# RWKV-6 attention beside a top-1 mixture of experts: leaves of 32 steps in place of 64 in the decay-weighted score matrix

## The chip, the cores and the metric

The kernel runs on one core of one Trainium2 chip. The metric is the device time of one execution in microseconds (us); the median of three runs is shown for the kernel before.

## What is computed

The input `x` has 4 sequences of 1024 tokens with 256 channels (4096 tokens). It is normalised, and two branches read it; the output is `x` plus both.

```
xn = layernorm(x)
# attention (RWKV-6), 4 heads of 64 channels
x_last = shift(xn); h = tanh((xn + (x_last - xn)*miu_x) @ A); miu = h @ Bp + lam      # 5 mixtures
w = td_miu + tanh(w_in @ tdA) @ tdB;  k = k_in @ Wk.T * exp(min(w,0));  v = v_in @ Wv.T
r = r_in @ Wr.T;  g = tanh(g_in @ Wg1) @ Wg2
y_t[i] = sum_j r_t[j] * (S[i,j] + u[j]*k_t[j]*v_t[i]);   S[i,j] <- S[i,j]*exp(w_t[j]) + k_t[j]*v_t[i]
attention = (groupnorm(y)*gamma + beta) * g @ Wo.T
# experts: each token goes to the expert (of 8) with the largest softmax(xn @ Wr + br)
ffn = max_prob * (relu(xn @ W1[e] + b1[e]) @ W2[e] + b2[e])
out = x + attention + ffn
```

## The kernel before, in words

**Chunks.** Time is cut into 8 chunks (`NCH`) of 128 steps, and the 4 sequences into two units `u` of two sequences (`UB`). One pair (u, c) is a unit of work with number q = 2c + u, 16 in all. Tokens are also sorted by expert into 39 tiles of 128 (`FT`), of which five go with each chunk. The order of work is written out by hand for each engine: TensorE (PE), VectorE (DVE), ScalarE (ACT), GpSimd (POOL) and SyncE (SP) each have a program, and semaphores join them. After a setup (to about 120 us), a loop over `c` interleaves the units: while unit (0, c) reads out its state, unit (1, c) builds its scores, and the projections of chunk c + 1 and the experts' matmuls are put between. Chunk 7 and the final sums (loads of `at_d` and `ys_d`, stores of `out`) stand behind the loop.

**The scores.** Within a chunk each head needs a 128 x 128 matrix of r_t times k_s times the decay between s and t, for s < t, and a diagonal with the bonus u. The decay is put in by doubling. `LEVELS = [0, 1, 2, 4, 8, 16, 32]` with `LEAF = 64`: the chunk is cut into leaves of 64 steps. `level(u, c, li)` of PE (L401 to L425) multiplies, in each leaf, all keys of the leaf by those queries that stand in the second half of a block of 2B steps. It loops over 2 channel groups, 2 sequences, 2 leaves and 2 heads: 16 matmuls of fp32 with 64 rows (channels of a head), 64 columns of weights (keys) and 32 moving columns (64 at level 0), each put at its own tile position of the array, one of four (row 0 or 64, column 0 or 64). The trace shows each such fp32 matmul as two weight loads and two matmuls. `level` of DVE (L903 to L920) then copies by a mask (`copy_predicated`) those pairs that belong to the level from PSUM (`pairs`, tensor LL) into `AP_`, 8 groups of 32 elements per partition (64 at level 0). `grow(u, c, B, i)` of DVE (L922 to L938) multiplies the queries of the second halves and the keys of the first halves by the decays, three tensor_tensor instructions, before the next level.

**The last block.** `block(u, c)` of PE (L427 to L438) multiplies the first 64 keys by the last 64 queries: 8 matmuls 64 x 64 on two tile positions. `block` of ACT (L1260 to L1265) copies it from PSUM into the score matrix `AT`, and `spread` of ACT (L1267 to L1272) copies the leaves from `AP_` onto the diagonal of `AT`, one activation for each leaf. After it, `bonus` (L1250) of ACT makes `Ku`, which level 0 of the next unit needs, `read_out` of PE (L450) uses `AT`, and `gated`, `gated_back` and `output` end the unit with the gate.

**What sets the order around the change.** `pairs` is one buffer: a level's matmuls wait until DVE has copied the level before (semaphore `a`), and level 0 of the next unit until ACT has copied the block (`big`). `lev` counts the groups of PE, `NPAIR = NLEV + 1` in a unit. `grow(u, c, 64)` waits for the block's matmuls. PE runs, for unit (1, c): level 5, gate_down, down, tokens, level 6, hidden, gated_back, block, output. ACT runs tokens, gated_back, block, spread, bonus, hidden there.

Of the kernel before, what the change touches and what calls it, by code (L numbers as in the profile page):

```python
# [11 lines left out]
ACT = mybir.ActivationFunctionType  # L12
AX = mybir.AxisListType

P = 128
NB, T, C = 4, 1024, 256
TOK = NB * T
CC = C // P
HEAD = 64
H2 = P // HEAD  # L20
# [7 lines left out]
GROUPS = CC * H2  # L28
EPS_LN = 1e-5
EPS_GN = 1e-5 * GROUPS  # L30
LEAF = 64
LEVELS = [0, 1, 2, 4, 8, 16, 32]
UB = NB // 2
UN = UB * P
NU = 2 * NCH
# [18 lines left out]
CHUNK_TOT = sum(COLS // B for B in (1, 2, 4, 8, 16, 32, 64))  # L54

NLEV = len(LEVELS)
NPAIR = NLEV + 1

LSTEP = 512 // (CC * UB)
NGROW = 7  # L60
# [17 lines left out]
def program(nc, io):  # L78
    with ExitStack() as ctx:
# [194 lines left out]
        def tensor_program(pe):  # L274
# [47 lines left out]
            def mixed(u, c, n):  # L322
                q = seq(u, c)
                if n == 0:
                    pe.wait_ge(s[f"cr{u}"], CRN * (c + 1))
                    if q > 1:
                        pe.wait_ge(s["r"], q)
                        if q == 2:
                            pe.wait_ge(s["tg"], 1)
                    elif q:  # L330
                        pe.wait_ge(s["step"], 9)
                elif n == 1:
                    if q > 1:
                        pe.wait_ge(s["tg"], q)
                elif n == 2:
                    pe.wait_ge(s["m"], nth(u, c, 1))
                elif n == 3:
                    pe.wait_ge(s["d"], q + 1)
                else:
                    pe.wait_ge(s["m"], nth(u, c, 3))  # L340
                bk = bank(u, c, f"m{n}")
                for cc in range(CC):
                    i1 = pe.matmul(bk[:, cc * UN:(cc + 1) * UN], bst[:, n, cc * P:(cc + 1) * P], cd[:, u, n, :].bitcast(F32R), start=True, stop=True)  # L343
                i1.then_inc(s["mm"])
# [56 lines left out]
            def level(u, c, li):  # L401
                q = seq(u, c)
                if li == 0:
                    pe.wait_ge(s["ku"], q + 1)
                    pe.wait_ge(s["r"], q + 1)
                    if q:
                        pe.wait_ge(s["big"], q)
                else:
                    pe.wait_ge(s["a"], NLEV * q + li)
                    if li > 1:  # L410
                        pe.wait_ge(s["gr"], NGROW * q + li - 1)
                keys = Ku if li == 0 else K[:, u]
                for cc in range(CC):
                    for b in range(UB):
                        for k in range(P // LEAF):
                            at = slice(LEAF * k, LEAF * (k + 1))
                            for h in range(H2):
                                rows = slice(HEAD * h, HEAD * (h + 1))
                                now = R[rows, u, cc, b, at]
                                if li:  # L420
                                    B = LEVELS[li]
                                    now = now.rearrange("p (n h t) -> p n h t", h=2, t=B)[:, :, 1, :]
                                i1 = pe.matmul(pairs[at, (h * CC + cc) * UB + b, 0:LEAF if li == 0 else LEAF // 2], keys[rows, cc, b, at], now,  # L423
                                               start=True, stop=True, tile_position=(HEAD * h, LEAF * k))
                i1.then_inc(s["lev"])  # L425

            def block(u, c):  # L427

                q = seq(u, c)
                pe.wait_ge(s["gr"], NGROW * q + 6)  # L430
                pe.wait_ge(s["a"], NLEV * (q + 1))
                for cc in range(CC):
                    for b in range(UB):
                        for h in range(H2):
                            rows = slice(HEAD * h, HEAD * (h + 1))
                            i1 = pe.matmul(pairs[0:LEAF, (h * CC + cc) * UB + b, 0:LEAF], K[rows, u, cc, b, 0:LEAF],  # L436
                                           R[rows, u, cc, b, LEAF:P], start=True, stop=True, tile_position=(HEAD * h, 0))
                i1.then_inc(s["lev"])  # L438

            def key_back(u, c):  # L440
# [145 lines left out]
            level(0, 0, 3)  # L586
            level(0, 0, 4)
            level(0, 0, 5)
            level(0, 0, 6)
            block(0, 0)  # L590
            for c in range(NCH - 1):
                f = FPT * c
                mixed(0, c + 1, 0)
# [27 lines left out]
                gate_down(0, c + 1)  # L621
                down(f + 1)
                tokens(f + 2)
                level(1, c, 6)
                hidden(f + 2)
                gated_back(0, c)
                block(1, c)
                output(0, c)
                mixed(1, c + 1, 0)
                mixed(1, c + 1, 1)  # L630
# [26 lines left out]
                level(0, c + 1, 5)  # L657
                hidden_back(f + 4)
                gate_down(1, c + 1)
                level(0, c + 1, 6)  # L660
                down(f + 4)
                gated_back(1, c)
                block(0, c + 1)
                output(1, c)
            c, f = NCH - 1, FPT * (NCH - 1)
            key_back(0, c)
# [22 lines left out]
            level(1, c, 5)  # L689
            down(f + 2)  # L690
            tokens(f + 3)
            level(1, c, 6)
            hidden(f + 3)
            block(1, c)
            hidden_back(f + 3)
            key_back(1, c)
            read_out(1, c, 0)
# [8 lines left out]
        def vector_program(dve):  # L706
# [215 lines left out]
            def grow(u, c, B, i):  # L922
                q = seq(u, c)
                if B == 1:
                    dve.wait_ge(s["d"], q + 1)
                else:
                    dve.wait_ge(s["gr"], NGROW * q + i)
                if B == LEAF:
                    dve.wait_ge(s["lev"], NPAIR * (q + 1))
                if B == 64 and q > 1:  # L930
                    dve.wait_ge(s["S_dec"], q - 1)
                n = COLS // (2 * B)
                tt = totals(u, B).rearrange("p (n h) -> p n h", h=2)
                r2 = flat4(R[:, u]).rearrange("p (n h t) -> p n h t", h=2, t=B)[:, :, 1, :]
                k2 = flat4(K[:, u]).rearrange("p (n h t) -> p n h t", h=2, t=B)[:, :, 0, :]
                dve.tensor_tensor(r2, r2, bcast(tt[:, :, 0], B), ALU.mult)  # L936
                dve.tensor_tensor(k2, k2, bcast(tt[:, :, 1], B), ALU.mult)  # L937
                dve.tensor_tensor(totals(u, 2 * B), tt[:, :, 0], tt[:, :, 1], ALU.mult).then_inc(s["gr"])  # L938
# [133 lines left out]
            levels(0, 0, 1)  # L1072
            mixed(1, 0, 4)
            added(1, 0, 4)
            levels(0, 0, 2, 3, 4, 5, 6)
            grow(0, 0, 64, 6)
            for c in range(NCH - 1):
                f = FPT * c
# [22 lines left out]
                grow(1, c, 16, 4)  # L1101
                normed(0, c)
                expert_out(f + 1)
                levels(1, c, 6)
                gated(0, c)
                grow(1, c, 64, 6)
                out(0, c)
# [22 lines left out]
                level(0, c + 1, 5)  # L1130
                grow(0, c + 1, 16, 4)
                normed(1, c)
                levels(0, c + 1, 6)
                gated(1, c)
                grow(0, c + 1, 64, 6)
                expert_out(f + 4)
# [16 lines left out]
            out(0, c)  # L1153
            levels(1, c, 5)
            expert_out(f + 2)
            levels(1, c, 6)
            grow(1, c, 64, 6)
            decay_state(1, c)
            add_state(1, c)
# [17 lines left out]
        def scalar_program(act):  # L1177
# [79 lines left out]
                                        ACT.Copy, scale=cvec(UU, cc))  # L1257
                i1.then_inc(s["ku"])

            def block(u, c):  # L1260
                q = seq(u, c)
                act.wait_ge(s["lev"], NPAIR * (q + 1))
                if q > 1:
                    act.wait_ge(s["y"], q - 1)
                act.activation(AT[0:LEAF, u, :, :, :, LEAF:P].rearrange("p h c b n -> p (h c b) n"), pairs[0:LEAF, :, 0:LEAF], ACT.Copy).then_inc(s["big"])  # L1265

            def spread(u, c):  # L1267
                act.wait_ge(s["a"], NLEV * (seq(u, c) + 1))
# [82 lines left out]
            receptance(1, 0)  # L1351
            gate_down(0, 0)
            gate_down(1, 0)
            block(0, 0)
            act.wait_ge(s["z_pool"], 4)
            spread(0, 0)
            act.wait_ge(s["ex"], 1)
            for c in range(NCH - 1):
                f = FPT * c
                bonus(1, c)  # L1360
                tokens(f)
                decay_down(0, c + 1)
                key_back(0, c)
                decay(0, c + 1)
                hidden(f)
                squares(0, c)
                rectified(f)
                tokens(f + 1)
                value(0, c + 1)
                hidden(f + 1)  # L1370
                receptance(0, c + 1)
                rectified(f + 1)
                gate_down(0, c + 1)
                tokens(f + 2)
                if c == 0:
                    act.wait_ge(s["z_pool"], 5)
                gated_back(0, c)
                block(1, c)
                spread(1, c)
                bonus(0, c + 1)  # L1380
                hidden(f + 2)
                key_back(1, c)
                rectified(f + 2)
                decay_down(1, c + 1)
                decay(1, c + 1)
                tokens(f + 3)
                squares(1, c)
                hidden(f + 3)
                value(1, c + 1)
                rectified(f + 3)  # L1390
                tokens(f + 4)
                receptance(1, c + 1)
                hidden(f + 4)
                rectified(f + 4)
                gate_down(1, c + 1)
                gated_back(1, c)
                block(0, c + 1)
                spread(0, c + 1)
            c, f = NCH - 1, FPT * (NCH - 1)
            bonus(1, c)  # L1400
# [10 lines left out]
            hidden(f + 2)  # L1411
            rectified(f + 2)
            tokens(f + 3)
            hidden(f + 3)
            block(1, c)
            spread(1, c)
            rectified(f + 3)
            key_back(1, c)
# [252 lines left out]
```

## Time and profile before

| | |
|---|---|
| median of 3 runs | 771.65 us (765.67 to 775.11) |
| the profiled execution | 771.65 us, span from first to last instruction 770.3 us |
| mean granted TensorE clock | 0.936 of 2.4 GHz |
| PE / PEld busy | 655.0 us (85%) / 482.5 us (63%) |
| DVE / ACT / POOL busy | 456.5 us (59%) / 233.2 us (30%) / 169.8 us (22%) |

PE is the TensorE's matmuls, PEld its weight loads, which lie beside matmuls. A group of instructions is named by its line, engine, operation and output<-input. The profile was taken from one execution; ends of matmuls are modelled.

### The profile page before, as it was taken

The page shows a single profiled execution, that of the slowest core. Times are in us where ns is not written, and L with a number is a line of the kernel's source. Part 1 is how long each engine was busy: PE and PEld are TensorE (multiplying, and loading weights), DVE is VectorE, ACT ScalarE, POOL GpSimd, SP SyncE. Part 2 cuts the span into 40 slices and gives each one's busy share as a digit, 9 for nine tenths or more (in the row PEclk, how much of TensorE's full clock was granted, in tenths as well). Part 3 has the DMA queues.
Part 4 walks back from the last instruction along what each step waited for, and adds up shares of the span by engine and source line. Part 5 has one row for each costly group of instructions (what it writes and reads, how often), then busy time and mean ns, then how long its engine had stood idle before and what let it go on. Part 6 is the DMA issues. An engine that isn't in the chain of part 4 may idle for free. (4 is left out here: it accounts for less than half of the span.)

```text
span 770.3 us, 18489 instructions
## 1 busy us (share of the span) xinstructions
PE 655.0 (85%) x7266; PEld 482.5 (63%) x7266; DVE 456.5 (59%) x1130; ACT 233.2 (30%) x540; POOL 169.8 (22%) x155
## 2 busy tenths in 40 slices
PE   0897489699989998999899989998999899987830
PEld 0786277476757675767576757676767676664620
DVE  2784865457566756575667566746664666545316
ACT  0584011124232423242324232423242323232300
POOL 2120002013141314131413131323132313232010
PEclk9998569599999999999999999999999999999955
DMA  8677816503022301330223012302231221111089
GB/s 258 189 200 222 256 61 227 110 23 83 22 63 63 84 26 56 66 84 22 67 59 83 29 61 58 84 28 65 55 84 33 62 52 50 35 57 31 26 283 351
DMA packets 73335, 72.52 MB, mean 94 GB/s; under 512 B 6401, under 2 KB 66530, under 8 KB 73250
## 3 DMA queue, kind: packets, MB, share of 16 engines
q1 hardware_dynamic: 67490, 59.25, 27.2%
q0 software_dynamic: 3744, 10.23, 4.2%
q10 hardware_dynamic: 2016, 1.87, 0.9%
q8 instruction: 59, 0.97, 0.5%
q14 instruction: 26, 0.21, 0.1%
HBM read 48.91 MB, written 22.41 MB: 93 GB/s over the span
## 5 line engine op out<-in xcount | busy, mean ns | idle before, releaser
L1451 POOL DMA_INDIRECT ys_d<-ys,dst_row x39 | 39.9, 1023 | 347.3 <-DVE ys L1005 346.1
L920 DVE COPY_PREDICATED AP_<-msk,LL 128x256 f32<-128x256 uint32 x96 | 51.2, 533 | 66.2 <-PE LL L423 54.2
L423 PEld LDWEIGHTS LL<-R,K 64*64 64x64 f32 x3072 | 55.2, 137 | 46.0 <-issue 26.2
L526 PE MATMUL PS<-w,xsT 128*128 x156 | 78.6, 628 | 1.7 <-ACT xsT L1301 1.7
L540 PE MATMUL PS<-w,hsT 128*128 x312 | 77.1, 390 | 1.9 <-ACT hsT L1315 1.9
L423 PE MATMUL LL<-R,K 64*64 64x32 f32 x3072 | 65.4, 224 | 11.9 <-DVE D L938 10.7
L885 DVE SCALAR_TENSOR_TENSOR mix<-PS,vec,ba 128x256 f32<-128x256 f32 x150 | 65.3, 477 | 13.3 <-PE PS L343 12.3
L936 DVE TENSOR_TENSOR R<-R,D 128x256 f32<-128x256 f32 x112 | 51.0, 455 | 25.1 <-issue 20.9
L540 PEld LDWEIGHTS PS<-w,hsT 128*128 128x128 f32 x312 | 56.1, 190 | 15.1 <-issue 8.7
L937 DVE TENSOR_TENSOR K<-K,D 128x256 f32<-128x256 f32 x112 | 54.1, 483 | 0.0
L893 DVE TENSOR_TENSOR mix<-mix,xnT 128x512 f32<-128x512 f32 x75 | 52.0, 693 | 2.6
L1315 ACT ACTIVATE hsT<-PS,b1c 128x128 f32<-128x128 f32 x156 | 44.4, 373 | 11.0 <-PE PS L532 11.0
L343 PE MATMUL PS<-cd,bst 128*128 128x256 f32 x160 | 40.7, 347 | 6.3 <-DMA cd<-cdl_d 4.1
L526 PEld LDWEIGHTS PS<-w,xsT 128*128 128x128 f32 x156 | 28.6, 196 | 25.7 <-issue 24.4
L1445 POOL DMA_INDIRECT xs<-xn_d,src_row x39 | 38.3, 982 | 26.7 <-PE PS L515 15.9
L1435 POOL TENSOR_TENSOR gn<-gn,small 128x8 f32<-128x8 f32 x16 | 26.8, 1673 | 73.3 <-DVE gn L973 73.3
L1005 DVE TENSOR_TENSOR ys<-PS,b2t 128x256 f32<-128x256 f32 x39 | 16.5, 422 | 43.8 <-PE PS L540 43.7
L501 PE MATMUL YB<-wo,sq 128*128 128x256 f32 x128 | 35.1, 422 | 1.8 <-ACT sq L1293 0.7
L465 PE MATMUL YB<-V,AT 128*128 128x64 f32 x256 | 35.6, 262 | 0.0
L1308 ACT ACTIVATE hs<-PS 128x512 f32<-128x512 f32 x39 | 23.1, 593 | 40.4 <-PE PS L526 40.4
L343 PEld LDWEIGHTS PS<-cd,bst 128*128 128x128 f32 x160 | 26.3, 203 | 13.2 <-issue 5.4
L1301 ACT ACTIVATE xsT<-PS 128x256 f32<-128x256 f32 x39 | 14.9, 381 | 63.6 <-PE PS L515 63.6
(164 smaller groups left out, 1167.5 us busy)
## 6 DMA issues: line engine op xcount, KB each, us to landing
w<-in_W SPq DMA_DIRECT2D x16, 512.0 KB, 8.1
cd<-cdh_d SPq DMA_DIRECT2D x32, 160.0 KB, 4.6
cd<-cdl_d SPq DMA_DIRECT2D x32, 160.0 KB, 4.8
b2t<-in_b SPq DMA_DIRECT2D x39, 128.0 KB
w<-in_x SPq DMA_DIRECT2D x8, 512.0 KB, 13.2
xn_d<-w SPq DMA_DIRECT2D x8, 512.0 KB
res<-in_x SPq DMA_DIRECT2D x16, 256.0 KB, 3.0
w<-ys_d SPq DMA_DIRECT2D x4, 1024.0 KB, 9.5
```

The costliest lines, as they stand in the source:

```text
L343: i1 = pe.matmul(bk[:, cc * UN:(cc + 1) * UN], bst[:, n, cc * P:(cc + 1) * P], cd[:, u, n, :].bitcast(F32R), start=True, stop=True)
L423: i1 = pe.matmul(pairs[at, (h * CC + cc) * UB + b, 0:LEAF if li == 0 else LEAF // 2], keys[rows, cc, b, at], now, start=True, stop=True, t ...
L526: i1 = pe.matmul(FB[:, :], xsT[:, cc, :], w1[:, bass.ds(number[f] * (CC * HID) + cc * HID, HID)], start=(cc == 0), stop=(cc == 1))
L540: i1 = pe.matmul(FB[:, 0:C], hsT[:, k, :], w2[:, bass.ds(number[f] * (HC * C) + k * C, C)], start=(k == 0), stop=(k == HC - 1))
L885: i1 = dve.scalar_tensor_tensor(mixed_in(u, c, n, cc), bk[:, cc * UN:(cc + 1) * UN], cvec(LAM + CC * n, cc), steps(u, c)[:, cc, :, :].rear ...
L893: dve.tensor_tensor(buf, buf, xunit(u, c, 1), ALU.add).then_inc(s["x"])
L920: dve.copy_predicated(to, m, pairs[:, :, 0:LEAF // 2].rearrange("p g (n t) -> p g n t", t=B)).then_inc(s["a"])
L936: dve.tensor_tensor(r2, r2, bcast(tt[:, :, 0], B), ALU.mult)
L937: dve.tensor_tensor(k2, k2, bcast(tt[:, :, 1], B), ALU.mult)
L1315: i1 = act.activation(hsT[:, k, :], FA[:, k * P:(k + 1) * P], ACT.Relu, bias=b1c[:, bass.ds(number[f] * HC + k, 1)])
L1445: pool.indirect_dma_start(xs[:, f % 2, :], None, xn_d, bass.IndirectOffsetOnAxis(src_row[:, f:f + 1], 0)).then_inc(s[f"xs{f % 2}"], 16)
L1451: pool.indirect_dma_start(ys_d, bass.IndirectOffsetOnAxis(dst_row[:, f:f + 1], 0), ys[:, f % 2, :], None).then_inc(s[f"ys{f % 2}"], 16)
```

## The change

The leaf becomes 32 steps. There are six levels in place of seven, each with 32 matmuls (four leaves, eight tile positions of 64 rows x 32 columns, 32 columns of weights, 16 moving columns; 32 at level 0), and `copy_predicated` and the mask shrink with the leaf. The pairs between neighbouring leaves, which were level 6, are now a second call of `block`, with B = 32 (16 matmuls with 32 columns of weights and 32 moving columns on four tile positions), and ACT instead of DVE copies them, by two activations; the block with B = 64 waits for these. `spread` becomes four activations of 32 partitions x 256. `grow(32)` waits for the matmuls of the block of 32. One wait (`tg` at q = 2) is left out.

```diff
-LEAF = 64
-LEVELS = [0, 1, 2, 4, 8, 16, 32]
+LEAF = 32
+LEVELS = [0, 1, 2, 4, 8, 16]
...
-NPAIR = NLEV + 1
+NPAIR = NLEV + 2
...
                     if q > 1:
                         pe.wait_ge(s["r"], q)
-                        if q == 2:
-                            pe.wait_ge(s["tg"], 1)
...
                     if q:
-                        pe.wait_ge(s["big"], q)
+                        pe.wait_ge(s["big"], 2 * q)
...
-            def block(u, c):
-
-                q = seq(u, c)
-                pe.wait_ge(s["gr"], NGROW * q + 6)
-                pe.wait_ge(s["a"], NLEV * (q + 1))
+            def block(u, c, B):
+                q = seq(u, c)
+                if B == 32:
+                    pe.wait_ge(s["gr"], NGROW * q + 5)
+                    pe.wait_ge(s["a"], NLEV * (q + 1))
+                else:
+                    pe.wait_ge(s["gr"], NGROW * q + 6)
+                    pe.wait_ge(s["big"], 2 * q + 1)
                 for cc in range(CC):
                     for b in range(UB):
-                        for h in range(H2):
-                            rows = slice(HEAD * h, HEAD * (h + 1))
-                            i1 = pe.matmul(pairs[0:LEAF, (h * CC + cc) * UB + b, 0:LEAF], K[rows, u, cc, b, 0:LEAF],
-                                           R[rows, u, cc, b, LEAF:P], start=True, stop=True, tile_position=(HEAD * h, 0))
+                        for s0 in range(0, P, 2 * B):
+                            for h in range(H2):
+                                rows = slice(HEAD * h, HEAD * (h + 1))
+                                i1 = pe.matmul(pairs[s0:s0 + B, (h * CC + cc) * UB + b, 0:B], K[rows, u, cc, b, s0:s0 + B],
+                                               R[rows, u, cc, b, s0 + B:s0 + 2 * B], start=True, stop=True, tile_position=(HEAD * h, s0))
...
-                level(1, c, 6)
+                block(1, c, 32)
                 hidden(f + 2)
                 gated_back(0, c)
-                block(1, c)
+                block(1, c, 64)
...
-                if B == LEAF:
-                    dve.wait_ge(s["lev"], NPAIR * (q + 1))
+                if B >= 32:
+                    dve.wait_ge(s["lev"], NPAIR * q + NLEV + (1 if B == 32 else 2))
...
-                levels(1, c, 6)
+                grow(1, c, 32, 5)
                 gated(0, c)
                 grow(1, c, 64, 6)
...
-            def block(u, c):
-                q = seq(u, c)
-                act.wait_ge(s["lev"], NPAIR * (q + 1))
+            def block(u, c, B):
+                q = seq(u, c)
+                act.wait_ge(s["lev"], NPAIR * q + NLEV + (1 if B == 32 else 2))
                 if q > 1:
                     act.wait_ge(s["y"], q - 1)
-                act.activation(AT[0:LEAF, u, :, :, :, LEAF:P].rearrange("p h c b n -> p (h c b) n"), pairs[0:LEAF, :, 0:LEAF], ACT.Copy).then_inc(s["big"])
+                for s0 in range(0, P, 2 * B):
+                    i1 = act.activation(AT[s0:s0 + B, u, :, :, :, s0 + B:s0 + 2 * B].rearrange("p h c b n -> p (h c b) n"),
+                                        pairs[s0:s0 + B, :, 0:B], ACT.Copy)
+                i1.then_inc(s["big"])
...
                 tokens(f + 2)
...
+                block(1, c, 32)
                 gated_back(0, c)
-                block(1, c)
+                block(1, c, 64)
```

The same is done for unit (0, c + 1) in the loop (ACT: behind `gate_down`), ahead of the loop (both blocks in a row, behind level 5) and behind it.

## Rows read from the trace of the kernel before

**Rows 1.** The page: busy time, share of the span, instructions of each engine; granted clock.
```profile
PE 655.0 (85%) x7266; PEld 482.5 (63%) x7266; DVE 456.5 (59%) x1130; ACT 233.2 (30%) x540; POOL 169.8 (22%) x155
...
PEclk9998569599999999999999999999999999999955
```
**Rows 2.** Busy time by stretch: PE, PEld, DVE, ACT, POOL, clock, DMA share, GB/s.
```profile
394.00:462.00 68.00, 64.51 (x682) 45.63 (x684) 41.10 (x100) 21.50 (x52) 20.46 (x18) 1.00 0.18 55
```
**Rows 3.** Waits over the whole span: us in total, times, longest.
```profile
DVE AP_ L920 <- PE LL L423: 54.2, 36, 3.7
...
PE LL L423 <- DVE D L938: 10.7, 19, 1.4
```
**Rows 4.** Waits of PE's matmuls from 190 to 700 us.
```profile
PE YB L494 <- DVE z L992: 10.0, 7, 1.5
...
PE LL L423 <- ACT Ku L1256: 3.8, 6, 0.8
```
**Rows 5.** Groups by line and shape: busy us, mean ns of one, idle before, releaser.
```profile
L423 PEld LDWEIGHTS LL<-R,K 64*64 64x64 f32 x3072 | 55.2, 137 | 46.0 <-issue 26.2 <-DVE AP_ L920 14.6 <-DVE AP_ L913 2.6
...
L920 DVE COPY_PREDICATED AP_<-msk,LL 128x256 f32<-128x256 uint32 x96 | 51.2, 533 | 66.2 <-PE LL L423 54.2 <-remote 10.7
...
L465 PEld LDWEIGHTS YB<-V,AT 128*128 128x128 f32 x256 | 33.7, 192 | 0.0
...
L1271 ACT ACTIVATE AT<-AP_ 64x512 f32<-64x512 f32 x32 | 19.9, 622 | 0.2
...
L1301 ACT ACTIVATE xsT<-PS 128x256 f32<-128x256 f32 x39 | 14.9, 381 | 63.6 <-PE PS L515 63.6
L1256 ACT ACTIVATE Ku<-K,vec 128x256 f32<-128x256 f32 x32 | 14.5, 500 | 3.7 <-DVE K L901 3.4
...
L913 DVE COPY_PREDICATED AP_<-msk,LL 128x512 f32<-128x512 uint32 x16 | 11.6, 726 | 34.7 <-PE LL L423 34.7
...
L938 DVE TENSOR_TENSOR D<-D 128x256 f32<-128x256 f32 x16 | 6.7, 419 | 0.0
...
L938 DVE TENSOR_TENSOR D<-D 128x128 f32<-128x128 f32 x16 | 4.5, 284 | 0.0
```
**Rows 6.** Weight loads of 64 and of 32 columns: ns min/median/max.
```profile
L423 PEld LDWEIGHTS LL<-R,K x3072: 129/135/228, 126.8 to 719.5; 64*64 64x64 f32 x192
...
L303 PEld LDWEIGHTS YB<-D,tg x640: 106/110/178, 30.2 to 72.2; 128*32 128x32 f32 x160
```
**Rows 7.** Timeline, weight loads on four tiles, two tiles, the whole array.
```profile
410.97 0.56 PEld L423 LDWEIGHTS LL<-R,K 64*64 64x64 f32 x32 [0.17 <-issue]
...
414.14 0.54 PEld L436 LDWEIGHTS LL<-R,K 64*64 64x64 f32 x16 [0.17 <-issue]
...
422.16 0.53 PEld L465 LDWEIGHTS YB<-V,AT 128*128 128x128 f32 x4
```
**Rows 8.** Timeline, the first four loads of that level alone.
```profile
410.97 0.15 PEld L423 LDWEIGHTS LL<-R,K 64*64 64x64 f32 x4 [0.17 <-issue]
```
**Rows 9.** Timeline, the end of unit 1's gate in one period.
```profile
373.84 1.33 POOL L1458 TENSOR_TENSOR yn<-yn,gab 128x512 f32<-128x512 f32 x1
373.97 1.49 DVE L937 TENSOR_TENSOR K<-K,D 128x256 f32<-128x256 f32 x1
...
375.45 0.68 DVE L992 TENSOR_TENSOR z<-yn,YB 128x512 f32<-128x512 f32 x1
376.18 0.42 PEld L494 LDWEIGHTS YB<-con,z 128*128 128x128 f32 x4 [1.85 <-DVE z L992]
```
**Rows 10.** Timeline, ScalarE from `spread` to `Ku` of the next unit.
```profile
415.96 1.26 ACT L1271 ACTIVATE AT<-AP_ 64x512 f32<-64x512 f32 x2
...
417.25 0.91 ACT L1256 ACTIVATE Ku<-K,vec 128x256 f32<-128x256 f32 x2
...
418.20 0.56 PEld L423 LDWEIGHTS LL<-R,Ku 64*64 64x64 f32 x32 [1.05 <-ACT Ku L1256]
```
**Rows 11.** Timeline, two levels in a row ahead of the loop, at half clock.
```profile
136.99 0.98 PEld L423 LDWEIGHTS LL<-R,K 64*64 64x64 f32 x32 [1.51 <-DVE AP_ L920]
...
138.16 0.43 DVE L920 COPY_PREDICATED AP_<-msk,LL 128x256 f32<-128x256 uint32 x1 [1.28 <-PE LL L423]
...
139.46 0.97 PEld L423 LDWEIGHTS LL<-R,K 64*64 64x64 f32 x32 [1.50 <-DVE AP_ L920]
```

More of the change, by code:

```diff
@@ L588, in tensor_program @@
             level(0, 0, 5)
-            level(0, 0, 6)
-            block(0, 0)
+            block(0, 0, 32)
+            block(0, 0, 64)
             for c in range(NCH - 1):
@@ L659, in tensor_program @@
                 gate_down(1, c + 1)
-                level(0, c + 1, 6)
+                block(0, c + 1, 32)
                 down(f + 4)
                 gated_back(1, c)
-                block(0, c + 1)
+                block(0, c + 1, 64)
                 output(1, c)
@@ L691, in tensor_program @@
             tokens(f + 3)
-            level(1, c, 6)
+            block(1, c, 32)
             hidden(f + 3)
-            block(1, c)
+            block(1, c, 64)
             hidden_back(f + 3)
@@ L1074, in vector_program @@
             added(1, 0, 4)
-            levels(0, 0, 2, 3, 4, 5, 6)
+            levels(0, 0, 2, 3, 4, 5)
+            grow(0, 0, 32, 5)
             grow(0, 0, 64, 6)
@@ L1132, in vector_program @@
                 normed(1, c)
-                levels(0, c + 1, 6)
+                grow(0, c + 1, 32, 5)
                 gated(1, c)
@@ L1155, in vector_program @@
             expert_out(f + 2)
-            levels(1, c, 6)
+            grow(1, c, 32, 5)
             grow(1, c, 64, 6)
@@ L1353, in scalar_program @@
             gate_down(1, 0)
-            block(0, 0)
+            block(0, 0, 32)
+            block(0, 0, 64)
             act.wait_ge(s["z_pool"], 4)
@@ L1376, in scalar_program @@
                     act.wait_ge(s["z_pool"], 5)
+                block(1, c, 32)
                 gated_back(0, c)
-                block(1, c)
+                block(1, c, 64)
                 spread(1, c)
@@ L1395, in scalar_program @@
                 gate_down(1, c + 1)
+                block(0, c + 1, 32)
                 gated_back(1, c)
-                block(0, c + 1)
+                block(0, c + 1, 64)
                 spread(0, c + 1)
@@ L1413, in scalar_program @@
             tokens(f + 3)
+            block(1, c, 32)
             hidden(f + 3)
-            block(1, c)
+            block(1, c, 64)
             spread(1, c)
```

## The prediction

> **What bounds the kernel now.** I read the page first: PE is busy for 655 us of the 770.3 us span, DVE for 456.5, ACT for 233.2, and the clock is at full speed in the loop and lower at both ends [rows 1]. Then the busy time by stretch, which says where this share comes from: in a stretch of 68 us in the middle of the loop PE is busy for 64.5, at the clock 1.00, while DVE has 41.1 and ACT 21.5 [rows 2]. So in the loop, some 530 us, PE's order of work is the bound, and an edit counts by what it does to PE's own time and to the few waits of PE. The waits say it from the other side: DVE stands 54.2 us in 36 waits for PE's levels, while PE's largest wait for this chain is 10.7 us in 19 times, for DVE's `grow` [rows 3]. In the loop PE waits 10.0 us for `z` and 3.8 us for `Ku` [rows 4]. Less work on DVE can therefore give back only a part of 10 to 20 us; the question is what twice as many small matmuls cost PE.
>
> **The forecast's base.** The profiled execution took 771.65 us, which is also the median; the span is 770.3, and 1.35 us lie around it. The sum is made against 771.65.
>
> **PE, levels.** A level is now 32 weight loads (two for each of 16 fp32 matmuls) over four tile positions and takes 0.56 us in weight loads; the block is 16 loads over two positions and takes 0.54; on the whole array four loads take 0.53 [rows 7]. With the time of one load taken off (0.135 us for 64 columns [rows 6], 0.19 for 128 [rows 5]), the loads follow each other after (0.56 - 0.135)/31 = 13.7 ns, (0.54 - 0.135)/15 = 27 ns and (0.53 - 0.19)/3 = 113 ns. Times the positions that work side by side this is 55, 54 and 113 ns: each position has a pace of its own, about 0.85 ns for each column of weights, whether 32 or 64 columns move, and positions add up. After the change a level is 64 loads with 32 columns over eight positions. A load of 32 columns takes 110 ns in this trace, 25 less than one of 64 [rows 6]; so a position's pace would be 55 - 27 = 28 to 31 ns, and eight of them give 3.5 to 4 ns for each load. The level would take 63 x 4 + 110 = 0.36 us, against 0.56. That is the best case. The nearest row for how fast one load can follow another is the start of a level: four loads in 0.15 us, (0.15 - 0.129)/3 = 7 ns [rows 8]. If 7 ns is a floor, the level takes 63 x 7 + 110 = 0.55 us, as now. If neither holds, and the average pace of today (13.7 ns) is what PE can take of such pairs, it takes 63 x 13.7 + 110 = 0.97 us. I take 0.41, nearer to the first, because the pace of a position is what all three rows obey and four loads at a start need not be at a floor. 96 levels (six in 16 units) times 0.15 is 14.4 us; bounds 96 x 0.20 = 19 us gained and 96 x 0.41 = 39 us lost. Of a gain not all counts: in each period of the loop about 2 to 3 of 12 levels lie in a stretch that ends in a wait of PE for something else (`z`, `Ku`), so three quarters are on the path: 10.8 us.
>
> **PE, the pairs of neighbouring leaves.** Level 6 (0.56 us) becomes a block of 32 loads with 32 columns over four positions: 31 x 8 + 110 = 0.36 us. 16 x 0.20 x 0.75 = 2.4 us gained; between 0 and 3.2.
>
> **DVE, copies.** The copy of a level takes 0.43 us where the pairs lie in runs of 4 and more steps [rows 11]; the mean over all is 533 ns, since at B = 1 and 2 it is longer, and level 0 takes 726 for 512 elements [rows 5]. What half the elements save is seen on a neighbour: 128x256 in 419 ns, 128x128 in 284 [rows 5], so 0.14 us for the short ones and up to 0.28 for B = 1, 2 and level 0; and the copy of level 6 goes. That is about 0.28 + 2 x 0.28 + 3 x 0.14 + 0.43 = 1.7 us in a unit, 27 us of DVE's busy time. On the path it counts only where PE waits for the chain: 19 waits [rows 3] x 0.14 = 2.7 us; between 0 and 5. The best place to see it is ahead of the loop, where levels follow each other without cover: one round takes 2.47 us, of which PE has 1.17 up to the copy [rows 11].
>
> **The wait for `z`.** PE stands 1.45 to 1.6 us in each period for unit 1's `z`. Here `grow(32)` (L937) and POOL's affine (L1458) run side by side to 375.2 and 375.46, and `z` starts at 375.45 [rows 9]. Without the copy `grow` is done earlier, but `z` still needs POOL's result at 375.2. Seven periods times 0.2 us is 1.4 us; between 0 and 3, as unit 0's `z` may gain up to 0.4 us too, most of it behind PE's own matmuls.
>
> **ACT.** The block of 32 adds two activations of 256 elements from PSUM; it stands ahead of `gated_back`, where ACT waits for PE anyway, and PE has `hidden` or `down` and `gated_back` before it needs `big`. So I cost it at nothing; if that cover is gone, it is 2 x 0.38 us (`xsT`'s copy of the same size [rows 5]). `spread` becomes four activations with 256 elements in place of two with 512. Two copies took 1.26 us with 512 elements, and two `Ku` activations with 256 took 0.91 [rows 10]: four are 1.7 to 1.8 us, 0.5 more. Behind them on ACT's queue stands `bonus`, and PE waited 1.05 us for its `Ku` [rows 10]. `z` and PE's block come about 0.2 earlier there, so 0.3 us in each of seven periods is lost: 2.1 us; between 0 and 5. `big` now comes from the second call, and PE's block of 64 waits for the first. Ahead of the loop nothing is put between the two, and PE stands there for one ACT copy, 0.8 us once, while `grow(32)` runs. The dropped wait on `tg`, the smaller mask and the longer program of PE cost nothing that a row shows.
>
> **Sum.** -10.8 - 2.4 - 2.7 - 1.4 + 2.1 = -15.2 us, so 771.65 - 15.2 = 756.4 us (2.0% less). With the bounds of these terms in the case in which a position keeps its own pace: 748 to 764.
>
> A rule speaks against this change. The Trainium skill, "TensorEngine Tiling (Array Packing)", section "Instruction Overhead", says that each matmul has some 60 cycles of overhead, so that one free column costs as much as 60, and that a tiling factor shouldn't be taken from a dimension that is small already. The moving side goes from 32 to 16 columns here. The trace agrees in that 32 and 64 moving columns have one pace (0.56 us for 32 loads, 0.54 for 16 [rows 7]); whether the overhead is one for each position or one for the whole queue decides between my sum and the slower rival below.
>
> **Rivals.**
> (a) *A floor of 7 ns between loads.* For it: the four loads of rows 8, and that the clock of the array has no part in it. Then a level stays at 0.55 us, the block of 32 takes 0.36, and what is left is -2.4 - 2.7 - 1.4 + 2.1 = -4.4, with some 4 us more ahead of the loop and behind it, where the array runs at half clock and a level took 0.98 us [rows 11]: 763 us, within 2%.
> (b) *Slower: PE's queue takes a pair of load and matmul only every 13.7 ns, whatever the position.* Place: all 96 levels; price 0.97 - 0.56 = 0.41 us each, 39 us; it decides from 9.5 ns for a pair on (where the level is 0.15 us longer and eats the rest of the gain). For it: 13.7 ns is the fastest mean pace of loads that the trace has over a whole level. Against it: one load followed another after 7 ns, and the pace halves with two positions, so that it is the position that is seen. 39 - 8 = +31: 803 us.
> (c) *ScalarE becomes the wait.* The copies by ACT add up to 0.76 + 0.5 us in a unit; if PE's block of 64 and `Ku` both end up behind an expert's activations, 15 x 1.26 = 19 us come back, and 771.65 - 17.3 + 19 is 773 us. Against it: ACT is busy for 21.5 of 68 us [rows 2].
> (d) *The edit moves work from an engine that isn't the bound, and PE's gain is eaten by its other waits.* DVE loses 27 us, PE nothing: 768 us. I put it together with (a) as "no change".
> (e) *More than forecast*: a level at 0.36 us, nearly all of it on the path, and the lockstep chains at both ends shorter by 0.3 us in each of some ten rounds: 742 us.
>
> **How the numbers follow.** My case has 0.47, (a) with (d) 0.23, (c) 0.08, (b) 0.14, (e) 0.08. The time is that of my case, 756.4 us. The range goes from 741 to 785 us: it takes in (e), my case, (a), (c), and the part of (b) with a pace just over the point from which it decides. 2% is 15.4 us, about what a measurement of this kernel can tell from no change; so faster by over 2% means below 756.2, which is half of my case, all of (e) and a little of the rest: 0.40. Slower by over 2% is above 787: (b) and a small part of (c), 0.16. Within 2% is the rest, 0.44.
>
> **What would show it.** Right, if the group of weight loads at L423 lasts 0.36 to 0.45 us for 64 loads in the loop's timeline, PE's busy time falls although it has some 3000 more matmuls, DVE's falls by 25 to 30 us with copies of 0.30 us, and the waits of PE for `Ku` grow by 0.2 to 0.4 us. Rival (a) shows as 0.55 us for a level; (b) as 0.9 or more and PE's busy time above 680; (c) as waits of PE at the block of 64 for ACT. I am wrong as a whole if levels take longer than now, or if they are shorter and the end doesn't move, because `z` through POOL holds every period.

## The result, and the profile after

The changed kernel takes 793.61 us (median of 4 runs, 788.18 to 794.72), the kernel before 771.58 in the same comparison: a ratio of 1.030 (1.025 to 1.035). It is 3% slower, where 2% faster was forecast, and the time lies outside the range. The page of its profiled execution, busy time, share and instructions by engine, then the granted clock and the packets of instructions:

```profile
span 793.6 us, 24695 instructions
PE 669.2 (84%) x10338; PEld 496.1 (63%) x10338; DVE 432.7 (55%) x1114; ACT 250.8 (32%) x604; POOL 171.2 (22%) x155
...
PEclk9997568698999999999999999999999999999965
...
q8 instruction: 83, 1.36, 0.7%
```

Beside [rows 1], DVE fell by 23.8 us, near the 27 of the forecast, and the mean clock of the profiled executions is nearly the same (0.932 after, 0.936 before). PE, which was to fall, rose by 14.2 us, and the span by 23.3: some 9 us are new idle time of PE. The middle of the loop looks hardly different from [rows 2], but with far more instructions (columns as there):

```profile
402.00:472.00 70.00, 65.65 (x1022) 47.86 (x1021) 39.24 (x103) 24.11 (x63) 19.57 (x17) 1.00 0.14 40
```

The waits of PE from 190 to 715 us (us in total, times, longest) name the new one:

```profile
PE LL L421 <- issue: 13.5, 30, 0.5
PE LL L421 <- ACT Ku L1259: 6.7, 7, 1.0
PE YB L496 <- DVE z L994: 5.5, 7, 0.8
```

`Ku` grew from 3.8 to 6.7 us and `z` fell from 10.0 to 5.5 [rows 4]. The first line has no partner: PE stands 30 times in front of a matmul of a level and waits for nothing that the profile shows. The groups by shape, with idle time and releasers at the end:

```profile
L421 PE MATMUL LL<-R,K 64*32 64x16 f32 x5120 | 67.0, 187 | 24.4 <-issue 19.4 <-DVE D L940 4.3
...
L421 PEld LDWEIGHTS LL<-R,K 64*32 64x32 f32 x5120 | 55.8, 107 | 54.4 <-issue 47.4 <-DVE AP_ L922 3.6
...
L922 DVE COPY_PREDICATED AP_<-msk,LL 128x128 f32<-128x128 uint32 x80 | 28.4, 355 | 91.4 <-PE LL L421 89.5
L1277 ACT ACTIVATE AT<-AP_ 32x256 f32<-32x256 f32 x64 | 26.2, 410 | 0.6
L1269 ACT ACTIVATE AT<-LL 32x256 f32<-32x256 f32 x32 | 11.9, 371 | 9.6 <-PE LL L438 9.4
```

Against [rows 3, 5]: the copies became short, and DVE's wait for levels grew from 54.2 to 89.5 us although there are fewer of them. The timeline shows both what a level costs and where the idle time is. Weight loads of one level in the loop, its first 33 and last 31 loads each alone, and the block of 32:

```profile
449.29 0.63 PEld L421 LDWEIGHTS LL<-R,K 64*32 64x32 f32 x64 [0.33 <-issue]
...
449.29 0.24 PEld L421 LDWEIGHTS LL<-R,K 64*32 64x32 f32 x33 [0.33 <-issue]
449.52 0.40 PEld L421 LDWEIGHTS LL<-R,K 64*32 64x32 f32 x31
...
424.80 0.34 PEld L438 LDWEIGHTS LL<-R,K 64*32 64x32 f32 x32 [0.17 <-issue]
```

A load takes 107 ns, so the first 33 follow each other at (0.24 - 0.107)/32 = 4.2 ns, which is near the forecast's pace of a position. The next one starts 0.1 us later, and the last 31 follow at (0.40 - 0.107)/30 = 9.8 ns. The level takes 0.63 us, not 0.41, and that is longer than the 0.56 of [rows 7]. Then unit 0's level 4, with GpSimd below it:

```profile
454.83 0.48 PEld L421 LDWEIGHTS LL<-R,K 64*32 64x32 f32 x46
455.75 0.16 PEld L421 LDWEIGHTS LL<-R,K 64*32 64x32 f32 x4 [0.44 <-issue]
456.49 0.19 PEld L421 LDWEIGHTS LL<-R,K 64*32 64x32 f32 x6 [0.58 <-issue]
457.26 0.15 PEld L421 LDWEIGHTS LL<-R,K 64*32 64x32 f32 x5 [0.59 <-issue]
458.00 0.15 PEld L421 LDWEIGHTS LL<-R,K 64*32 64x32 f32 x3 [0.58 <-issue]
...
455.19 0.99 POOL L1461 DMA_INDIRECT ys_d<-ys,dst_row  x1 [12.90 <-DVE ys L1007]
456.48 0.98 POOL L1455 DMA_INDIRECT xs<-xn_d,src_row  x1 [0.30 <-issue]
```

This level takes 3.3 us. It stops four times, after 46, 4, 6 and 5 loads. The first stop begins 0.1 us after GpSimd begins to issue the first of two indirect DMAs (L1461, L1455), and the last one ends 0.5 us after the second issue is over. The same happens in all seven periods. The data of these DMAs can't be what is in the way at first: in the microsecond of the first stop (columns as in [rows 2]) the DMA share is 0.00.

```profile
455.00:456.00 1.00, 0.66 (x50) 0.47 (x35) 0.97 (x3) 0.09 (x1) 0.81 (x1) 1.00 0.00 0
```

In the kernel before, the same place looks harmless:

```profile
364.52 0.56 PEld L423 LDWEIGHTS LL<-R,K 64*64 64x64 f32 x32
...
364.87 1.00 POOL L1451 DMA_INDIRECT ys_d<-ys,dst_row  x1 [12.76 <-DVE ys L1005]
...
366.18 0.98 POOL L1445 DMA_INDIRECT xs<-xn_d,src_row  x1 [0.30 <-issue]
...
367.77 0.43 DVE L920 COPY_PREDICATED AP_<-msk,LL 128x256 f32<-128x256 uint32 x1 [1.54 <-remote]
```

The level's loads are through at 365.1, ahead of the trouble. Only its copy on DVE starts late, at 367.77, 2.7 us behind them. For 1.54 us of this DVE had nothing else to do, and the profile puts that part down to "remote". It is a row that I had passed over: "<-remote 10.7" in [rows 5] is these seven.

Ahead of the loop, levels in a row, as in [rows 11]. The first line is one more level of the kernel before, the one ahead of those in [rows 11]:

```profile
134.89 0.59 PEld L423 LDWEIGHTS LL<-R,K 64*64 64x64 f32 x32 [1.49 <-DVE AP_ L920]
...
141.02 0.65 PEld L421 LDWEIGHTS LL<-R,K 64*32 64x32 f32 x64 [1.36 <-DVE AP_ L922]
...
143.00 0.49 PEld L421 LDWEIGHTS LL<-R,K 64*32 64x32 f32 x36 [1.33 <-DVE AP_ L922]
...
144.99 0.32 PEld L421 LDWEIGHTS LL<-R,K 64*32 64x32 f32 x28 [1.50 <-issue]
```

Here one round takes 1.98 us instead of 2.47, but most of this is not the change: the clock was granted at 0.50 in the rounds of [rows 11] and still at 1.00 when the level at 141.02 ran. The round of the kernel before that began at full clock took 136.99 - 134.89 = 2.10 us, so the change gives about 0.1. The level at 143.00 then loses 1.5 us in a gap of its own, with no work of GpSimd beside it. The end of the gate and ScalarE's work, for [rows 9, 10]:

```profile
427.34 0.42 PEld L496 LDWEIGHTS YB<-con,z 128*128 128x128 f32 x4 [0.76 <-DVE z L994]
...
429.45 1.68 ACT L1277 ACTIVATE AT<-AP_ 32x256 f32<-32x256 f32 x4
431.15 0.91 ACT L1259 ACTIVATE Ku<-K,vec 128x256 f32<-128x256 f32 x2
432.11 0.65 PEld L421 LDWEIGHTS LL<-R,Ku 64*32 64x32 f32 x64 [1.17 <-ACT Ku L1259]
```

### The profile page after: what moved, and what is told of

Same layout as the page of the kernel before. It is cut to its first block and busy times, and to the rows that moved or that the text cites. A ratio compares the mean times of both kernels' runs of the same rounds, so it can differ in the third digit from the quotient of the medians.

```text
span 793.6 us, 24695 instructions
## 1 busy us (share of the span) xinstructions
PE 669.2 (84%) x10338; PEld 496.1 (63%) x10338; DVE 432.7 (55%) x1114; ACT 250.8 (32%) x604; POOL 171.2 (22%) x155
## 5 line engine op out<-in xcount | busy, mean ns | idle before, releaser
L1461 POOL DMA_INDIRECT ys_d<-ys,dst_row x39 | 40.0, 1026 | 347.3 <-DVE ys L1007 346.1
L421 PEld LDWEIGHTS LL<-R,K 64*32 64x32 f32 x5120 | 55.8, 107 | 54.4 <-issue 47.4
L421 PE MATMUL LL<-R,K 64*32 64x16 f32 x5120 | 67.0, 187 | 24.4 <-issue 19.4
L528 PE MATMUL PS<-w,xsT 128*128 x156 | 76.8, 616 | 3.5 <-ACT xsT L1307 3.5
L922 DVE COPY_PREDICATED AP_<-msk,LL 128x128 f32<-128x128 uint32 x80 | 28.4, 355 | 91.4 <-PE LL L421 89.5
L1321 ACT ACTIVATE hsT<-PS,b1c 128x128 f32<-128x128 f32 x156 | 44.4, 373 | 10.7 <-PE PS L534 10.7
L1455 POOL DMA_INDIRECT xs<-xn_d,src_row x39 | 38.3, 982 | 27.1 <-PE PS L517 16.1
L1242 ACT ACTIVATE R<-PS 128x512 f32<-128x512 f32 x16 | 9.6, 597 | 96.0 <-PE PS L364 96.0
```

The costliest lines, as they stand in the source:

```text
L528: i1 = pe.matmul(FB[:, :], xsT[:, cc, :], w1[:, bass.ds(number[f] * (CC * HID) + cc * HID, HID)], start=(cc == 0), stop=(cc == 1))
L1321: i1 = act.activation(hsT[:, k, :], FA[:, k * P:(k + 1) * P], ACT.Relu, bias=b1c[:, bass.ds(number[f] * HC + k, 1)])
L1455: pool.indirect_dma_start(xs[:, f % 2, :], None, xn_d, bass.IndirectOffsetOnAxis(src_row[:, f:f + 1], 0)).then_inc(s[f"xs{f % 2}"], 16)
L1461: pool.indirect_dma_start(ys_d, bass.IndirectOffsetOnAxis(dst_row[:, f:f + 1], 0), ys[:, f % 2, :], None).then_inc(s[f"ys{f % 2}"], 16)
```

## The experiments

The theory: a level is now 128 instructions of PE (64 loads, 64 matmuls) instead of 64. The first half is at hand when the level may start, the rest comes only as fast as it is supplied, and that supply stops while GpSimd issues an indirect DMA. The expectations call this theory 1. The rivals: it is the eight narrow positions, not the number; it is the new order of block and copies; it is the waits of ScalarE. Eleven kernels ran. Each ratio is against the kernel before on the same chip (medians 767.5 to 768.5 us).

**GpSimd's two DMAs behind the level.** In the changed kernel (a_gate) and in the one before (b_gate) GpSimd waits for the level to be over:

```diff
                 tokens(f + 5)
+                pool.wait_ge(s["lev"], NPAIR * seq(0, c + 1) + 5)
                 expert_rows(f + 3)
```

> Edit: the changed kernel, and GpSimd issues its next indirect stores and loads (L1461, L1455) only after level 4 of unit 0 is done on PE, where that level now lasts 3.24 us with gaps of 0.5 to 0.7 us that begin 0.03 us after GpSimd's indirect DMA begins. Theory 1 (PE runs short of instructions while GpSimd issues indirect DMAs, and a level of 128 instructions isn't in PE's queue ahead of it): the level falls to about 0.55 us, some 2.0 to 2.7 us in each of seven periods of 78.5 us come back, 774 to 779 us. Theory 2 (the stall is PE's own: the register instructions of the tokens' value load stand ahead of this level, or the eight tile positions): the level stays at 3.2 us, 793 us, or a little more for the later stores.

Measured: 775.1 us, ratio 1.0087 (1.0059 to 1.0115), as theory 1 has it.

```profile
446.39 0.63 PEld L421 LDWEIGHTS LL<-R,K 64*32 64x32 f32 x64
...
447.42 0.99 POOL L1461 DMA_INDIRECT ys_d<-ys,dst_row  x1 [13.58 <-PE LL L421]
...
448.71 1.15 POOL L1455 DMA_INDIRECT xs<-xn_d,src_row  x1 [0.30 <-issue]
```

The level is in one piece, 0.63 us like the others. 2.1% of the 3.0% are gone with one wait on another engine (1.0302 against 1.0087, some 16 us), and PE's idle time inside levels over the whole span falls from the 19.4 us above to this line of the waits:

```profile
PE LL L421 <- issue: 6.8, 8, 2.4
```

> Edit: the same wait of GpSimd in the kernel before. There the level's matmuls (64 instructions) run in 0.45 us, but its semaphore comes 2.54 us after the last one, in each of seven periods, with the same two indirect DMAs beside it. Theory 1: what is late is again PE's supply or report while GpSimd issues; the semaphore comes at once, DVE's copy 1.1 to 1.5 us earlier, PE's wait for z (1.6 us) shrinks: 762 to 769 us. Theory 2: the semaphore stays late and the time at 771.6 us.

Measured: 763.59 us, ratio 0.9969 (0.9929 to 1.0009). The late signal is gone: the group of DVE's copies, beside its line in [rows 5], has no "remote" left.

```profile
L920 DVE COPY_PREDICATED AP_<-msk,LL 128x256 f32<-128x256 uint32 x96 | 51.1, 532 | 63.8 <-PE LL L423 63.0
```

So the collision was there before the change too, at a price of 0.3%, which is inside what the runs can tell from nothing: the 64 instructions were already with PE.

**More instructions on the old four positions.** The kernel before, in which unit 0's level 4 is done twice in a row, with nothing else changed (b_double); then the same with the wait above (b_dgate):

```diff
-                for cc in range(CC):
+                for cc in 2 * tuple(range(CC)) if li == 4 and u == 0 and c else range(CC):
```

> Edit: the kernel before, with the matmuls of level 4 of unit 0 in each period done twice (the second time over the same output), 128 instructions on four positions with 64 columns, next to the same GpSimd DMAs. Theory 1 (it is the number of instructions beyond PE's queue): gaps of 0.5 to 0.7 us in this level, 0.45 + 2.2 to 2.7 us more in each of seven periods, part of it taken from the wait for z: 783 to 791 us. Theory 2b (it is the eight positions with 32 columns): no gaps, 0.45 us more a period: 773 to 775 us.

Measured: 781.86 us, ratio 1.0184 (1.0111 to 1.0256); 1 us under the range expected of theory 1, and far from the 775 of its rival.

```profile
443.55 1.14 PEld L423 LDWEIGHTS LL<-R,K 64*64 64x64 f32 x50
443.91 0.99 POOL L1451 DMA_INDIRECT ys_d<-ys,dst_row  x1 [12.78 <-DVE ys L1005]
445.19 0.23 PEld L423 LDWEIGHTS LL<-R,K 64*64 64x64 f32 x6 [0.51 <-issue]
445.20 0.98 POOL L1445 DMA_INDIRECT xs<-xn_d,src_row  x1 [0.30 <-issue]
445.94 0.20 PEld L423 LDWEIGHTS LL<-R,K 64*64 64x64 f32 x5 [0.51 <-issue]
446.65 0.31 PEld L423 LDWEIGHTS LL<-R,K 64*64 64x64 f32 x3 [0.51 <-issue]
```

The same gaps with wide loads on four positions: the number of instructions makes them, not the shape.

> Edit: b_double (level 4 of unit 0 done twice, 128 instructions) with the wait of a_gate. Theory 1: both are needed, more instructions than PE's queue holds and GpSimd's issue beside them; here no gaps, the level lasts 1.0 us, 0.47 us a period over b_gate: 765 to 769 us. Rival (the second half of a long level is slow by itself): 775 us or more.

Measured: 765.23 us, ratio 0.9972 (0.9938 to 1.0006). Its level runs in one piece, 64 loads in 1.02 us, and costs nothing that can be measured once GpSimd is out of its way. The wait takes 2.1% away here too (1.0184 against 0.9972). So the gaps need both: a run of more than 64 PE instructions, and an indirect DMA issued beside it.

**A level that fits, on the new positions.** The changed kernel, in which levels 1 to 5 are made for the first sequence of a unit only, 64 instructions each (a_half); it leaves out the other sequence's scores there:

```diff
-                    for b in range(UB):
+                    for b in range(UB if li == 0 else 1):
```

> Edit: the changed kernel with levels 1 to 5 computed only for the first sequence of a unit (16 matmuls with 32 columns over eight positions, 64 instructions; the scores of the other sequence are left out of these levels). Theory 1 (a level has its own pace of 3 to 4 ns a load as long as it lies in PE's queue; what comes behind the first some 64 instructions has the pace of PE's supply, 8.3 ns a load, and stops while GpSimd issues): the weight loads of a level last 0.21 to 0.26 us against 0.63, no gaps in the loop, ten levels and the stall give back 4 to 6 us in each period: 748 to 762 us. Theory 2 (eight positions have a pace of 8 ns for each load): 0.36 us for a level and 765 to 775 us.

Measured: 757.62 us, ratio 0.9875 (0.9813 to 0.9937).

```profile
457.29 0.24 PEld L421 LDWEIGHTS LL<-R,K 64*32 64x32 f32 x32 [0.33 <-issue]
```

(0.24 - 0.107)/31 = 4.3 ns for each load all through the level, and no gap in a level of the loop, although GpSimd issues its DMAs as in the changed kernel. Eight positions do keep nearly the pace that the forecast gave them, as long as the level is no longer than this. The time itself is no measure of the change, as half of the work of these levels is left out.

**The reordering without the narrow tiles.** Leaves stay at 64 and the levels 0 to 16 as before; only the level of 32 steps becomes a block that ScalarE copies (hybrid). The edit is shown against the changed kernel:

```diff
-LEAF = 32
+LEAF = 64
 LEVELS = [0, 1, 2, 4, 8, 16]
...
+                if B == 32:
+                    act.wait_ge(s["a"], NLEV * (q + 1))
                 for s0 in range(0, P, 2 * B):
-                    i1 = act.activation(AT[s0:s0 + B, u, :, :, :, s0 + B:s0 + 2 * B].rearrange("p h c b n -> p (h c b) n"),
-                                        pairs[s0:s0 + B, :, 0:B], ACT.Copy)
+                    if B == 32:
+                        to = AP_[s0:s0 + B, :, :, :, B:2 * B]
+                    else:
+                        to = AT[s0:s0 + B, u, :, :, :, s0 + B:s0 + 2 * B]
+                    i1 = act.activation(to.rearrange("p h c b n -> p (h c b) n"), pairs[s0:s0 + B, :, 0:B], ACT.Copy)
```

> Edit: one part of the change alone: leaves of 64 with levels 0 to 16 as before (16 matmuls each), and only level 6 replaced by the block of 32 (16 matmuls with 32 columns), copied by ACT (into AP_). Both theories: no level has more than 64 instructions, so no new gaps; the block takes 0.26 us in place of 0.45, DVE loses 16 copies of 0.43 us, ACT gains 32 of 0.37: 765 to 770 us. If instead the two-step block or ACT's copies are what slows the changed kernel: 775 us or more.

Measured: 766.19 us, ratio 0.9968 (0.9933 to 1.0002), no gaps. The new order and ScalarE's two extra copies cost nothing that can be measured; what costs is in the levels.

**Is it any instruction of GpSimd?** a_gate, with two memsets on GpSimd where the DMAs had been, and the DMAs behind them (a_memset); the tile `dum` and the semaphore `dm` are new:

```diff
                 tokens(f + 5)
+                pool.wait_ge(s["fy"], f + 4)
+                for n in range(2):
+                    pool.memset(dum[:, :], 0.0).then_inc(s["dm"])
+                    pool.wait_ge(s["dm"], 2 * c + n + 1)
+                pool.wait_ge(s["lev"], NPAIR * seq(0, c + 1) + 5)
                 expert_rows(f + 3)
```

> Edit: a_gate (GpSimd's indirect DMAs behind level 4), and in their old place, at the same signal, two memsets of 128x1024 on GpSimd (0.95 us each). It asks what of GpSimd's work starves PE. Theory 1 (the issue of indirect DMAs): no gaps in the level, 775 to 778 us. Rival (any instruction of GpSimd beside a long run of small matmuls, by its port or its place): gaps come back, 788 us or more.

Measured: 784.48 us, ratio 1.022 (1.0148 to 1.0293). This misses both expectations and lies nearer to "any instruction". The timeline says otherwise:

```profile
368.13 0.63 PEld L422 LDWEIGHTS LL<-R,K 64*32 64x32 f32 x64
368.26 1.96 POOL L1501 MEMSET dum<- 128x1024 f32 x2 [12.67 <-DVE ys L1008]
370.50 1.09 POOL L1462 DMA_INDIRECT ys_d<-ys,dst_row  x1 [0.28 <-POOL dum L1501]
371.90 0.98 POOL L1456 DMA_INDIRECT xs<-xn_d,src_row  x1 [0.30 <-issue]
372.48 0.47 PEld L422 LDWEIGHTS LL<-R,K 64*32 64x32 f32 x45 [0.76 <-issue]
372.90 1.68 POOL L1446 TENSOR_TENSOR gn<-gn,small 128x8 f32<-128x8 f32 x1
373.26 0.28 PEld L422 LDWEIGHTS LL<-R,K 64*32 64x32 f32 x19 [0.32 <-issue]
```

The level beside the memsets is in one piece. They push the second DMA back into the next level, which has one gap of 0.32 us after 45 loads, and they push back GpSimd's part of the gate; PE's waits for `z` from 190 to 700 us are 12.9 us here, against 9.8 in a_gate. The gap begins 0.1 us after the DMA's issue is over, when GpSimd's L1446 has begun. In the changed kernel a level at 255.7 us has such a gap 0.2 us after an issue with nothing else on GpSimd, so L1446 is not needed for it. So of the two it is the issue of an indirect DMA. Other instructions of GpSimd than a memset were not tried. This kernel moved two things, and its time is no measure of either.

**ScalarE's `Ku`.** a_gate with `bonus` ahead of `spread` (a_bonus):

```diff
                 block(1, c, 64)
+                bonus(0, c + 1)
                 spread(1, c)
-                bonus(0, c + 1)
```

> Edit: a_gate with bonus ahead of spread on ACT for unit 0's next chunk. In a_gate PE waits 6.6 us in seven times for Ku. If spread's two more activations are what makes this wait longer than before (3.8 us), it goes, and 0.5 to 0.9 us a period come back: 769 to 772 us. Rival: the wait moves on to z or read_out: 775 us, as a_gate.

Measured: 774.09 us, ratio 1.0057 (1.0024 to 1.0089), with this among the waits of PE from 190 to 700 us:

```profile
PE PS L534 <- ACT hs L1314: 5.3, 7, 0.8
```

The wait for `Ku` (6.6 us in a_gate) is gone and one for `hs`, the next thing on ScalarE, stands in its place. The intervals of the two kernels overlap, so no gain is shown.

**A version that beats both?** Three waits of GpSimd, one ahead of each indirect DMA that falls beside a level, and the order of a_bonus, put into the changed kernel (a_gate3), the one before (b_gate3) and the hybrid (h_gate3):

```diff
+                pool.wait_ge(s["lev"], NPAIR * seq(1, c) + 4)
                 tokens(f + 3)
...
+                pool.wait_ge(s["lev"], NPAIR * (seq(1, c) + 1))
                 expert_rows(f + 1)
...
+                pool.wait_ge(s["lev"], NPAIR * seq(0, c + 1) + 5)
                 expert_rows(f + 3)
```

> Edit: the changed kernel with three waits of GpSimd, so that it issues its indirect DMAs behind level 4 of unit 0, behind level 3 of unit 1 (where 0.3 us was lost) and behind unit 1's block of 64 (whose semaphore comes 0.3 us late), and with bonus ahead of spread on ACT. Theory 1: beside a_gate's 16 us, 0.3 us a period from the second wait, up to 0.3 from the third, and up to 0.9 from Ku (four copies of spread stood ahead of it): 765 to 772 us. If Ku's wait only moves on to read_out, which needs spread: 773 to 776 us.

Measured: 769.73 us, ratio 1.004 (1.0 to 1.008).

> Edit: the same three waits and the same order of bonus and spread in the kernel before. Theory 1: one half of a_gate3's gain over a_gate, as levels of 64 instructions have no gaps and only semaphores come late: 758 to 763 us. Rival: no more than the first wait gave, 763 to 766 us.

Measured: 764.2 us, ratio 0.9977 (0.994 to 1.0015).

> Edit: hybrid (leaves of 64, level 6 replaced by the block of 32 with 16 matmuls, copied by ACT) with the same three waits and order. If the gains add up, hybrid's 0.3% and those of b_gate3: 755 to 761 us, the fastest version. If hybrid's gain was PE's shorter block and this is eaten by the wait for z, which stays at 1.7 us: as b_gate3.

Measured: 766.24 us, ratio 0.9961 (0.9928 to 0.9993).

With the DMAs kept out of most of its levels (a gap of 0.2 us in unit 0's level 0 stays in the loop) the changed kernel ends at the time of before, but not under it. The gain that I expected of the hybrid, 755 to 761 us, did not come, nor did the 758 to 763 us of b_gate3. The versions on the old tiles lie within each other's intervals, 0.2 to 0.4% under the kernel before. Only h_gate3's interval lies wholly under 1, and by less than 0.1%; none is a clear win.

## Why the prediction was wrong

**The step that failed** is one of half a sentence, "the longer program of PE cost nothing that a row shows", and with it the premise of the PE sum that all 64 pairs of a level are at hand when it starts. I had asked how fast positions take loads and never how fast loads reach them. The rows said that a level was 32 loads and 32 matmuls. How it goes on beyond 64 instructions was an unknown that needed a term of its own, and had none. It has two prices. The collision with GpSimd's DMAs is shown, by taking it away (a_gate), by making it in the old kernel (b_double) and by taking it away there again (b_dgate): 2.1% or some 16 us. The other is the slow second half of every level: 0.63 us where the sum has 0.41. That this half comes only beyond 64 instructions is shown by a_half; what it costs at the end of the kernel was not measured apart. The prediction had named its own sign: it is wrong as a whole if levels take longer than now, and they do, 0.63 us against 0.56.

**The terms.** *PE levels, -10.8:* the pace of a position was nearly right where it could show (4.2 ns for the first 33 loads, 4.3 in a_half, against 3.5 to 4), and the term has the wrong sign: (0.63 - 0.56) x 96 = +6.7 us before the gaps, an estimate from the two timelines. *Block of 32, 0.36 us:* measured 0.34, 7.5 ns for each load on four positions or 30 for one, as forecast. It has 64 instructions, like the levels of a_half. *DVE, -2.7:* DVE has 23.8 us less work, where 27 were forecast, with short copies of 0.29 us. This did reach PE, by more than forecast: PE's wait for `grow` in front of the levels fell from 10.7 us [rows 3] to 4.3 (in the group of L421's matmuls above). The same two waits where GpSimd is held back, b_gate and then a_gate:

```profile
PE LL L423 <- DVE D L938: 8.7, 12, 1.4
...
PE LL L421 <- DVE D L940: 4.5, 10, 1.3
```

The prices above were larger, so nothing of it is left in the time. *`z`, -1.4:* in a_gate the wait is 9.8 us, against 10.0 in [rows 4], so the gain is 0.2. (The prediction gives the two ends in [rows 9] the wrong way round: L937 ends at 375.46 and POOL's L1458 at 375.17. It reckoned with the right one for POOL.) The 5.5 us of the changed kernel are no gain either: the level in front had taken that time. *ACT, +2.1:* `spread` takes 1.68 us (1.7 to 1.8 forecast) and `Ku`'s wait grew by 2.9 us; but a_bonus shows that a wait for ScalarE stays also with `bonus` put first, and the hybrid that the extra copies of the block cost nothing that can be measured.

**The rivals.** The slower case (b) gave 803 us, the nearest number, by a mechanism that did not occur as it was told: a level of 0.97 us whatever the position. The mean pace is (0.63 - 0.107)/63 = 8.3 ns, under its point of 9.5, and PE's busy time 669.2, under its 680. Its idea that something other than the position sets the pace holds for the second half of a level alone, at 9.8 ns and not 13.7. The 7 ns floor of (a) is refuted by 4.2 ns. (c) is refuted for the block by the hybrid. (d) names the right engine, as PE's own work decides, but not the way: PE did not gain and then wait, it lost. The rule of the Trainium skill that the prediction had weighed ("TensorEngine Tiling (Array Packing)", section "Instruction Overhead") was not what decided either: in a_half, with 16 moving columns, a position's pace went down with the columns of its weights, from 55 to 8 x 4.3 = 34 ns.

**Still open.** a_gate is 0.9% over the kernel before, and over b_gate by 1.2% or 9 us (by the ratios; the two medians differ by 11.5). An estimate of its parts is +6.7 us (levels), +2.9 (`Ku`), -3.5 (block, 16 x 0.22), -4.2 (`grow`, 8.7 - 4.5) and +6.8 of gaps inside levels, 8.7 in all. Some may lie beside other waits, so this is no proof.

Of the 6.8 us of gaps, 1.8 stand ahead of the loop and behind it where an indirect DMA still falls beside a level. The other 5.0 are four gaps with no such DMA near, and the changed kernel has the same four (5.3 us), among them the one of 1.5 us behind 143 us. What makes these was not tried, but the traces point at PE's own program. The page has 83 packets of 16 KB on the instruction queue (q8) in place of 59 in the kernel before. In both traces each of the four gaps ends 1.3 to 1.5 us after such a packet has landed: the gap that ends at 144.99 us follows a packet that was under way from 142.3 to 143.5. And each stops behind the same matmul of the same level in both traces (63, 36, 61 and 50 of 64), wherever that level falls in time. No run changed this, so it stays a correlation.

Nor was it shown what in the issue of an indirect DMA holds PE up, or that it is the supply of instructions that stops. Supply is the reading that fits, because no matmul inside a level waits for a semaphore and because only what comes beyond 64 instructions is held up.

## What to carry to other kernels

Count the instructions of PE in each dense run of tiny matmuls, beside the columns they move: here the faster pace of more tile positions held only for the first 64 or so instructions of a run, and beyond them the finer split lost time. If the run must be longer, keep indirect DMAs of GpSimd out of it, by a wait or by the order of work, and look where they fall in the trace before the change. A group of copies released by "remote", or an operation of PE that waits for "issue" in the midst of one line, is worth a look at what GpSimd does at that moment.

## What was not expected of the hardware

Two indirect DMAs issued by GpSimd, 0.99 and 0.98 us, let PE have 4 to 6 pairs of load and matmul at a time, then 0.44 to 0.59 us of nothing. When PE had its work already, the copy that waits for the finished level started 2.7 us after its last load, 1.54 us of this idle. Two memsets of 0.98 us each did not stop the level beside them.

Within a level of 128 instructions loads followed at 4.2 ns for the first 33 pairs, then came 0.1 us of nothing, and the rest followed at 9.8 ns. The Trainium skill, "TensorE: Matmul & The Clock Gate", section "Architectural detail: the array is 16× 32×32, not 1× 128×128", gives TensorE a queue of 64 instructions; the trace agrees, as 33 pairs are 66, and so does the level of 64 in a_half, which has no slow half.
